# A new order of transposes and products on TensorE in a float32 attention block

**Trace summary.** The page is one execution under the profiler, slowest core; times in us unless marked ns, Lnnn a source line. Parts: engine busy times, 40 slices in busy tenths (PEclk is TensorE's granted clock), DMA queues, the critical chain, the costliest instruction groups (busy, mean ns, idle before and its releaser), DMA issues. The chain is left out here.

```text
span 2472.3 us, 47995 instructions
## 1 busy us (share of the span) xinstructions
PE 2408.1 (97%) x14609; PEld 2109.8 (85%) x14609; DVE 1736.5 (70%) x4620; ACT 1263.6 (51%) x2589; POOL 693.9 (28%) x869
## 2 busy tenths in 40 slices
PE   7999999999999999999999999999996999999998
PEld 6889889889999989888989899999995777878886
DVE  5777777777777777777777777777777555555553
ACT  4565555555565655555565555555554333223232
POOL 3333333233333333333333333333333011111100
PEclk9999999999999999999999999999997999999999
DMA  4000000100000001000000100000000000000000
GB/s 137 17 21 21 17 17 21 52 19 18 17 17 21 17 18 52 19 21 17 21 17 21 48 21 18 17 17 21 17 8 30 1 9 10 9 9 9 9 0 18
DMA packets 73308, 53.81 MB, mean 22 GB/s; under 512 B 3936, under 2 KB 73200, under 8 KB 73200
## 3 DMA queue, kind: packets, MB, share of 16 engines
q1 hardware_dynamic: 73200, 52.51, 7.1%
HBM read 48.30 MB, written 4.19 MB: 21 GB/s over the span
## 5 line engine op out<-in xcount | busy, mean ns | idle before, releaser
L707 POOL TENSOR_SCALAR probs<-probs,inverse 128x128 f32<-128x128 f32 (+7 forms) x512 | 384.3, 752 | 826.4 <-DVE inverse L650 826.0
L579 ACT ACTIVATE probs<-banks,shift 128x128 f32<-128x128 f32 (+7 forms) x512 | 380.1, 742 | 255.9 <-DVE shift L644 251.4
L585 ACT ACTIVATE probsT_high<-turnP 128x512 fp32r<-128x512 f32 (+2 forms) x640 | 323.8, 532 | 181.2 <-PE turnP L523 172.5
L654 DVE TENSOR_TENSOR probsT_low<-turnP,probsT_high 128x512 fp32r<-128x512 f32 (+2 forms) x640 | 375.8, 604 | 21.6 <-ACT probsT_high L585 14.3
L523 PE MATMUL turnP<-ident,probs 128*128 128x128 f32 x2304 | 340.2, 273 | 0.0
L641 DVE TENSOR_REDUCE row_max<-banks 128x1 f32<-128x128 f32 (+6 forms) x448 | 307.5, 686 | 0.0
L523 PEld LDWEIGHTS turnP<-ident,probs 128*128 128x128 f32 x2304 | 276.5, 141 | 31.0 <-issue 0.2
L445 PE MATMUL unitP<-probsT_high,v_low 128*128 128x512 f32 (+2 forms) x640 | 252.7, 395 | 3.2 <-DVE probsT_low L654 2.4
L513 PE MATMUL banks<-kT_high,qT_high 128*128 128x512 f32 (+2 forms) x768 | 234.8, 360 | 8.0 <-DVE kT_low L620 5.4
L445 PE MATMUL unitP<-probsT_low,v_high 128*128 128x512 f32 (+2 forms) x640 | 231.3, 361 | 0.0
L445 PE MATMUL unitP<-probsT_high,v_high 128*128 128x512 f32 (+2 forms) x640 | 231.0, 361 | 0.0
(11 more groups left out here) (153 smaller groups left out, 5901.6 us busy)
## 6 DMA issues: line engine op xcount, KB each, us to landing
raw_wqk<-in_L_attn_w_q SPq DMA_DIRECT2D x66, 128.0 KB, 2.2
raw_wqk<-in_L_attn_w_k SPq DMA_DIRECT2D x66, 128.0 KB, 2.3
raw_wv<-in_L_attn_w_v SPq DMA_DIRECT2D x33, 256.0 KB, 2.5
raw_wo<-in_L_attn_w_o SPq DMA_DIRECT2D x32, 256.0 KB, 2.7
x_stage<-in_L_attn_query SPq DMA_DIRECT2D x4, 1024.0 KB, 7.9
stream<-in_L_attn_query SPq DMA_DIRECT2D x4, 1024.0 KB, 6.0
out<-raw_ffn SPq DMA_DIRECT2D x8, 512.0 KB, 2.9
raw_ffn<-in_L_ffn_We_gate SPq DMA_DIRECT2D x2, 704.0 KB, 6.5
```

The costliest lines, as they stand in the source:

```text
L579: act.activation(probs[quad][:, i, 0:keys], slot[:, at0:at0 + keys], ACT.Exp, bias=shift[:, row:row + 1], scale=SCALE, accum_out=row_sum[: ...
L585: act.activation(high, source, ACT.Copy).then_inc(turn_high, 1)
L654: dve.tensor_tensor(low, source, high.bitcast(F32), ALU.subtract).then_inc(turn_low_done, 1)
L707: pool.tensor_scalar(r, r, inverse[:, row:row + 1], 1.0, ALU.mult, ALU.mult).then_inc(divided, 1)
```

**Old kernel.**

| | before |
|---|---|
| device time, median of 3 | 2474.0 us (2472.99 to 2474.13) |
| span of the profiled execution | 2472.3 us |
| TensorE matmul busy (PE) | 2408.1 us, 97% |
| VectorE busy (DVE) | 1736.5 us, 70% |
| ScalarE busy (ACT) | 1263.6 us, 51% |
| GpSimd busy (POOL) | 693.9 us, 28% |
| mean granted TensorE clock | 0.988 of full speed |

**Computes.**

```
q = (x @ w_q + b_q).reshape(4, 1024, 16, 128)      # k and v likewise
logits  = einsum('bthd,bThd->bhtT', q, k) / sqrt(128)
logits  = logits - 1e10 * (1 - causal_mask)
weights = softmax(logits)
attn    = einsum('bhtT,bThd->bthd', weights, v).reshape(4, 1024, 2048)
x = layernorm(x + attn @ w_o + b_o)
x = layernorm(x + ffn(x))
```

**Modification.** Only the list of TensorE's steps changes. Transposes stand in groups of two and three, products mostly in twos, and the scores and projections keep their order among themselves.

```diff
 TENSOR_ORDER = (
-    "s t t o0a t p s s t p s t p q1a k1a p t t p t s s p t p t s p v0 v1 t s v2 p p o0b",
-    "q1b p t k1b t t p v3 o1a s t p s p s p s t t t q2a p p t t s s p t p o1b p s t t s p",
-    "t p k2a q2b p p k2b",
+    "s t t t o0a p p s s t t s p p q1a k1a t t p p t t s s p p t t s v0 v1 p t s v2 p p o0b",
+    "q1b p k1b t t t v3 p o1a s t p s p s p s t t t q2a p p t t s s p o1b p t t s p t s",
+    "p k2a q2b p p k2b",
 )
```

**Effect.** The kernel now needs 11.7% more time.

The kernel takes 2762.1 us (median of five; 2757.9 to 2764.0) against 2474.0 us before: a ratio of 1.1166, 95% interval 1.1152 to 1.118. It is 288 us slower.

A forecast was written before the change was run, and what follows sets the result against it. TensorE was taken to bound attention; waits of 1.8 + 1.6 + 1.2 + 0.6 = 5.2 us a round, in 31 to 32 rounds about 160 us, less about 2 us saved, gave 2630 us, between 2585 and 2680 us.

The forecast's parts named there:

- TensorE bounds attention, so each wait placed there adds in full: In attention: TensorE is busy 97% of the span, so the change costs whatever wait it puts there.
- Three products follow too closely on what they need: Products at "v1 p", "v3 p" and "k1a t t p p" in each round wait 1.8, 1.6 and 1.2 us.
- 1.8 us behind v1: At "v1 p": the product needs v1's low half and waits at least 1.5 us, some 0.3 us more behind an exponential.
- 1.6 us behind v3: At "v3 p": the same wait as at "v1 p", about 1.6 us a round.
- 1.2 us behind the k projection: At "k1a t t p p": the second product waits for the turned block's low half, made after k's, about 1.2 us.
- The 0.3 us that the forecast added at v1: At "v1 p": some 0.3 us more wait where an exponential stands ahead on ScalarE.
- All smaller waits come to 0.6 us a round: Elsewhere in a round: transposes behind the divided rows and the last unit leaving PSUM, 0.6 us together.
- transposes behind the divided rows: At transposes behind the divided rows: one of the smaller waits, within 0.6 us a round, not priced singly.
- products behind a unit that leaves PSUM: At the last unit leaving PSUM: one of the smaller waits, within 0.6 us a round, not priced singly.
- A wait costs its idle time: At every new wait on TensorE: only the time waited was counted, 5.2 us a round in sum.
- Fewer runs of transposes save 0 to 3 us: 12 runs a round, not 17: slower successor and shorter start nearly cancel, 0 to 0.02 us saved for each run.
- The other way that the forecast named: Slack hides every wait and five runs saved give back 0.09 us each: 14 us, 2460 us; chance of faster 0.03.

**Why the prediction had the direction right and the size wrong.**

The forecast was 2630 us (2585 to 2680): slower, by waits of TensorE behind freshly made operands. It came out at 2762 us: 9.4 us more a round and not 5.2. Five points carried the forecast.

- **TensorE bounds attention, so each wait placed there adds in full.** Right. A round grew from 56.85 to 66.23 us at the same granted clock (1.00), with the other engines' busy time within 3%; 9.4 us in 31 rounds is the 288 us.
- **Three products follow too closely on what they need: 1.8 us behind v1, 1.6 us behind v3, 1.2 us behind the k projection, 4.6 us together.** Right in place and sum. From start to start they cost 1.68, 1.77 and 1.28 us, 4.7 us together. The 0.3 us that the forecast added at v1 for an exponential ahead on ScalarE does not show: ScalarE's copy of v1 began 0.08 us after v1's last record, and that of v3, with ScalarE idle before it, 0.04 us after. With the products behind v1 and v3 moved away the kernel took 2718 us and the wait behind v3 was nearly gone. The one behind v1 stayed at 1.1 us idle, as the move had put the next score's row maximum ahead of v1's low half in VectorE's list. In a kernel with these two and two more places of the order edited and one lag of ScalarE's list changed, putting v1's low half first again took this wait out and brought the time from 2610 to 2565 us.
- **All smaller waits come to 0.6 us a round.** This is the step that failed. The two kinds of wait it named, transposes behind the divided rows and products behind a unit that leaves PSUM, show no idle time in such a round. But the seventh and the fifteenth score of a round (s6, s14) and the projection o1b wait 1.41, 1.38 and 1.06 us for a PSUM bank whose earlier score ScalarE's exponential has not read yet: 3.9 us a round, some 120 of the 288 us. The forecast looked at the operands that TensorE reads and not at the bank that it writes. For the two scores the exponential was not late by its own length. Ahead of s6 its last operand, the row's shift, was ready 1.07 us before it started, and ScalarE did nothing until the copy of the finished unit, which stood ahead of it, could run. That order had turned over since the lists of ScalarE and VectorE are sorted by places in TensorE's list plus a lag for each kind of step, and regrouping changes the distances. With the one lag of that copy in ScalarE's list put right, and the lists of TensorE and VectorE kept, the kernel took 2707 us, 55 us less, and the scores' waits fell from 76.9 to 2.4 us of idle time; a projection (v0) that now came earlier waited for its own bank and took some 21 us back. At o1b no order had turned over: too few steps stand between the score and the projection that takes its bank.
- **A wait costs its idle time.** Too little by about 0.5 us a round: the matmul behind each wait lets its successor start some 0.1 us later than usual, as the one behind a run of transposes does.
- **Fewer runs of transposes save 0 to 3 us, since the two effects at a run's end cancel.** Right. With three runs a round left out of the kernel before, the two stretches that held them took 9.03 and 5.90 us, as before. The other way that the forecast named, 0.09 us saved for each run, is out. That kernel was still slower, 2491 us, by a wait of its own: a product that ends a unit was moved behind v3, so that the unit's copies, which stand ahead of v3's in both lists, were held up for it, and v3's with them.

So the main cause of the 288 us: in each round TensorE waits at six places for some 1.1 to 1.8 us, 4.7 of the 9.4 us at products set right behind what they need, 2.8 us at two scores whose bank comes free late by an order of ScalarE's list that the regrouping turned over, and 1.1 us at a projection that follows too closely on its bank's score; the rest is one small wait and the later second matmul behind each wait. A kernel with 12 runs a round, four places of the order edited and two lags changed still took 2565 us; the 92 us that it stays above the kernel before are waits of up to 0.6 us, read from the trace but not tested one by one.

**What to carry to other kernels.**

Where one engine's order of steps also sorts the lists of the others, a regrouping there is a change to all of them: work out the new lists, and ask at each turned pair whether the one in front waits for something later. Check for each moved step what it reads, what frees the buffer that it writes, and what now stands ahead of the makers of both. A longer spacing at one record (here 0.32 us in place of 0.23 us behind a run of transposes) is no price until the records beside it are counted too; a stretch between two fixed points, with and without, tells it at once.

**What the runs showed of the hardware.**

In this kernel a run of transposes costs nothing beyond its transposes: the product behind it lets its successor start 0.32 us later in place of 0.23 us, but a run of five reaches that product in 0.46 us, and stretches with two runs less or one less came out equal to 0.01 us. Records of transposes overlap, so their mean length of 273 ns isn't their price: in the kernel after, twelve in a row from 1085.92 us reached the next projection's start at 1087.14 us, so they took 1.22 us, about 0.1 us each.

The Trainium skill, TensorE: Matmul & The Clock Gate, section "Part 4: PE-mode transpose", tells of about 275 ns for a transpose in one kernel, beside a figure in isolation for 128x128 in bf16. The length of a record of this kernel's float32 transposes agrees (273 ns); their spacing in a run, about 0.1 us, is less than half of it, and the spacing is what the kernel pays.
